# A mixture-of-experts layer whose first expert matrices stay in SBUF and are copied per slot by VectorE

## The diff under test

All eight w1 matrices are loaded once by one DMA of 2 MB into `context`, whose 4096 columns they fill, as soon as L1 no longer needs it. `expert_w` shrinks to `expert_b`, which holds only the biases; the load per slot is then 132 columns in place of 644, into a ring of 7. For each slot VectorE reads the expert's number into a register and copies the expert's 128x512 block out of `context` into a ring of four places, three iterations ahead; TensorE waits for that copy as well as for the biases.

```diff
-WEIGHT_RING = 9
+BIAS_RING = 7
+COPY_RING = 4
@@
-        def slot_w1(slot):
-            return expert_block(slot)[:, 0:HID]
+        bias_ring = shared[:, 6 * HID:6 * HID + BIAS_RING * BW].rearrange("p (n f) -> p n f", f=BW)
@@
+        copy_homes = (q_one[:, 0, 2:4, :], shared[:, 4 * HID:6 * HID].rearrange("p (n f) -> p n f", f=HID))
+
+        def slot_w1(slot):
+            return copy_homes[slot % 2][:, slot // 2 % 2, :]
@@
-        expert_w = nc.dram_tensor("expert_w", (NE + 1, P, HID + BW), F32).ap()
+        expert_b = nc.dram_tensor("expert_b", (NE + 1, P, BW), F32).ap()
@@ sync
                 for first, last, of in ((0, NE, slice(0, NE)), (NE, NE + 1, slice(NE - 1, NE))):
-                    table = expert_w[first:last]
-                    sp.dma_start(table[:, :, 0:HID], A["L2_ffn_w1"][of]).then_inc(S("w_table"), 16)
@@ sync, after L1
+                sp.dma_start(context[:, :].rearrange("d (e f) -> d e f", e=NE),
+                             A["L2_ffn_w1"].rearrange("e d f -> d e f")).then_inc(S("w1_in"), 16)
@@ sync, each slot
-                    past(sp, "G_yo", s_no - WEIGHT_RING + 1)
+                    past(sp, "G_yo", s_no - BIAS_RING + 1)
                     name, landed = weights_in(s_no)
                     past(sp, name, landed)
-                    sp.dma_start(expert_block(s_no),
-                                 expert_w[bass.ds(row // REGION - part * (NE + 1), 1)].rearrange("e d f -> (e d) f")
+                    sp.dma_start(slot_biases(s_no),
+                                 expert_b[bass.ds(row // REGION - part * (NE + 1), 1)].rearrange("e d f -> (e d) f")
                                  ).then_inc(S(name), 16)
@@ tensor, before the w1 matmuls of slot t + 1
+                        pe.wait_ge(S("G_w1"), t + 2)
@@ vector
+                def copy_w1(slot):
+                    if slot % NS_PART == 0:
+                        dve.wait_ge(S("R_slots"), slot // NS_PART + 1)
+                    past(dve, "G_hp", slot - COPY_RING + 1)
+                    e = dve.value_load(expert_int[0:1, slot:slot + 1], min_val=0, max_val=NE - 1)
+                    dve.tensor_copy(slot_w1(slot), context[:, bass.ds(e * HID, HID)]).then_inc(S("G_w1"), 1)
+
+                dve.wait_ge(S("w1_in"), 16)
+                dve.wait_ge(S("t_s2"), 2 * 2 * NT)
+                copy_w1(0)
                 gates_of(0)
                 for t in range(-2, NS + 1):
                     if t in ROUTE_BEFORE:
                         iteration(ROUTE_BEFORE[t])
+                    if live(t + 3, NS):
+                        copy_w1(t + 3)
```

More of the change, by code:

```diff
@@ L123, in gated_layers, with slot_biases @@
         switch_b = sb("switch_b", [P, NE])
[L124 to L131, removed]
-        def slot_w1(slot):
-            return expert_block(slot)[:, 0:HID]
+        bias_ring = shared[:, 6 * HID:6 * HID + BIAS_RING * BW].rearrange("p (n f) -> p n f", f=BW)
+        def slot_biases(slot):
+            return bias_ring[:, slot % BIAS_RING, :]
         def slot_b1(slot, c):
-            return expert_block(slot)[:, HID + c:HID + c + 1]
+            return slot_biases(slot)[:, c:c + 1]
         def slot_b2(slot):
-            return expert_block(slot)[:, HID + NC:HID + BW]
+            return slot_biases(slot)[:, NC:BW]
         returned = (k_one[:, 0, :, :].rearrange("p i f -> p (i f)"), context[:, 0:NT_PART * P])
@@ L520, in _ @@
                 for first, last, of in ((0, NE, slice(0, NE)), (NE, NE + 1, slice(NE - 1, NE))):
-                    table = expert_w[first:last]
-                    sp.dma_start(table[:, :, 0:HID], A["L2_ffn_w1"][of]).then_inc(S("w_table"), 16)
-                    sp.dma_start(table[:, :, HID + NC:HID + BW],
+                    sp.dma_start(expert_b[first:last, :, NC:BW],
                                  A["L2_ffn_b2"][of].unsqueeze(1).broadcast_to([last - first, P, P])
@@ L526, in _ @@
                     for e in range(first, last):
-                        sp.dma_start(expert_w[e, :, HID:HID + NC],
+                        sp.dma_start(expert_b[e, :, 0:NC],
                                      A["L2_ffn_b1"][min(e, NE - 1)].rearrange("(c p) -> p c", p=P),
@@ L548, in _ @@
                 sp.wait_ge(S("t_s2"), 2 * 2 * NT)
-                sp.wait_ge(S("w_table"), 16 * (NE + 5))
+                sp.wait_ge(S("w_table"), 16 * (NE + 3))
                 for s_no in range(NS):
```

## What the kernel has to compute

```python
def _L2_ffn_ref(x, switch_w, switch_b, w1, b1, w2, b2):      # E, F = 8, 512; d = 128
    t = x.reshape(-1, d)
    route_prob = jax.nn.softmax(t @ switch_w + switch_b, axis=-1)
    route_prob_max = jnp.max(route_prob, axis=-1)
    routes = jnp.argmax(route_prob, axis=-1)
    out = jnp.zeros_like(t)
    for e in range(8):
        h = jax.nn.gelu(t @ w1[e] + b1[e])
        y = h @ w2[e] + b2[e]
        out = jnp.where((routes == e)[:, None], y, out)
    return (out * route_prob_max[:, None]).reshape(b, s, d)

x = x + jnp.tanh(g_ffn[2]) * _L2_ffn_ref(_layernorm(x, axis=-1), ...)
```

## Where the time went without the edit

| | |
|---|---|
| median of 3 runs | 1074.28 us (1070.13 to 1077.54) |
| span of the profiled execution | 1082.4 us |
| PE busy | 913.5 us (84%) |
| DVE busy | 743.3 us (69%) |
| ACT busy | 684.9 us (63%) |
| POOL busy | 468.1 us (43%) |
| chain that ended last | PE 61%, DVE 22%, issue 8%, POOL 3%, ACT 3%, DMA 2% |
| loads of `expert_w` blocks | 46, 322.0 KB each |

### Its profile

How to read it: one execution, slowest core, us unless ns; L and a number is a source line. 1 busy time by engine, 2 the same in 40 slices (tenths; PEclk the granted TensorE clock), 3 DMA queues, 4 the chain that set the end, 5 groups by cost and what they waited for, 6 DMA issues and landing times.

```text
span 1082.4 us, 29166 instructions
## 1 busy us (share of the span) xinstructions
PE 913.5 (84%) x9573; PEld 567.0 (52%) x9573; DVE 743.3 (69%) x2005; ACT 684.9 (63%) x1499; POOL 468.1 (43%) x999
## 2 busy tenths in 40 slices
PE   2898888995667856689999989878999899999898
PEld 2744444442345523334555544678864445454698
DVE  2667767765996979967888886337527776666344
ACT  3556666654875656667777764545676677775466
POOL 5422357671124523410144434668651258885200
PEclk9999989996667957799999999999999999999999
DMA  6977677636799997000000000866820001110011
GB/s 175 166 87 100 51 96 86 81 49 135 178 135 165 162 164 94 1 1 2 2 6 12 16 12 12 232 173 188 259 66 22 2 3 41 41 42 2 9 35 36
DMA packets 300444, 84.95 MB, mean 78 GB/s; under 512 B 211930, under 2 KB 287098, under 8 KB 300315
## 3 DMA queue, kind: packets, MB, share of 16 engines
q1 hardware_dynamic: 293962, 67.11, 38.3%
q0 software_dynamic: 5488, 15.88, 4.5%
q10 hardware_dynamic: 864, 0.27, 0.1%
HBM read 50.70 MB, written 35.51 MB: 80 GB/s over the span
## 4 chain that ended last, share of the span: by engine, by line
PE 61%; DVE 22%; issue 8%; POOL 3%; ACT 3%; DMA 2%; SPq 1%; DVEq 0%; ACTq 0%; POOLq 0%
PE bank L1284 16%; DVE nmax L1744 8%; PE bank L1316 7%; PE bank L1406 3%; PE bank L1298 3%; PE bank L1650 3%; PE bank L1642 3%; PE bank L1608 3%; PE bank L1596 3%; DVE small L1926 2%; PE bank L1287 2%; PE bank L1415 2%; PE bank L1274 2%; DVE stats L1679 1%; DVE q_one L1958 1%
## 5 line engine op out<-in xcount | busy, mean ns | idle before, releaser
L1744 DVE TENSOR_REDUCE nmax<-bank 128x8 f32<-128x1024 f32 x192 | 234.8, 1223 | 124.7 <-PE bank L1287 123.2
L960 ACT ACTIVATE probs_space<-bank 128x1024 f32<-128x1024 f32 x192 | 196.5, 1023 | 148.6 <-PE bank L1298 147.6
L1284 PE MATMUL bank<-q_one,k_all 32*128 32x512 f32 x768 | 218.1, 637 | 29.9 <-DVE nmax L1744 26.5
L1287 PE MATMUL bank<-k_one,q_all 32*128 32x512 f32 x768 | 217.4, 640 | 2.2 <-DVE nmax L1744 0.9
L1316 PEld LDWEIGHTS bank<-probs_space,vals 128*32 128x32 f32 x3072 | 73.0, 110 | 123.6 <-issue 122.8
L1316 PE MATMUL bank<-probs_space,vals 128*32 128x128 f32 x3072 | 125.6, 282 | 0.2 <-ACT probs_space L960 0.2
L1284 PEld LDWEIGHTS bank<-q_one,k_all 32*128 32x128 f32 x768 | 62.0, 185 | 59.2 <-issue 57.3
L647 POOL TENSOR_TENSOR var_b<-stats 128x8 f32<-128x8 f32 (+3 forms) x33 | 7.4, 223 | 175.2 <-DVE stats L1679 173.9
L722 POOL CAST nmax_parts<-nmax 128x16 bf16<-128x16 f32 x64 | 12.6, 196 | 160.9 <-DVE nmax L1744 145.5
L970 ACT ACTIVATE k_one<-k_all,one_head 128x512 f32<-128x512 f32 x96 | 68.9, 722 | 20.8 <-DVE k_all L1768 19.3
L1298 PE MATMUL bank<-nmax_one,ones_bf 12*128 12x512 bf16 x384 | 78.6, 381 | 0.0
(11 more groups left out here) (290 smaller groups left out, 2229.4 us busy)
## 6 DMA issues: line engine op xcount, KB each, us to landing
expert_rows<-zeros SPq DMA_DIRECT2D x8, 2322.0 KB, 38.4
context<-expert_w SPq DMA_DIRECT2D x31, 322.0 KB
k_one<-expert_w SPq DMA_DIRECT2D x15, 322.0 KB
late<-_L_ffn_down_weights_dram POOLq DMA_DIRECT2D x9, 512.0 KB, 5.4
late<-in_L_ffn_up_weights_dram POOLq DMA_DIRECT2D x9, 512.0 KB, 4.0
q_one<-expert_rows SPq DMA_DIRECT2D x46, 64.5 KB
q_scratch<-late SPq DMA_DIRECT2D x8, 256.0 KB
v_scratch<-moe_w SPq DMA_DIRECT2D x8, 256.0 KB
```

The costliest lines, as they stand in the source:

```text
L960: act.activation(probs[:, 2 * g:2 * g + 2, :, :].rearrange("k g i q -> k (g i q)"), bank_pair[1][:, :, :].rearrange("k g f -> k (g f)"), A ...
L1284: pe.matmul(bank[2 + s], group(k_all, u, 2 * g + s), group(q_one, u, 2 * g + s), start=not masked, stop=False)
L1287: m = pe.matmul(bank[s], group(q_all, v, 2 * f + s), group(k_one, v, 2 * f + s), start=not masked, stop=True)
L1744: dve.tensor_reduce(nmax[:, u % 2, 0, :].rearrange("q (g i) -> q g i", i=HG)[:, 2 * g:2 * g + 2, :], bank_pair[0][:, :, :].rearrange("q g ...
```

## On the chip

The edit cost 0.86% of the run time.

The changed kernel takes 1083.13 us (median of 9 runs, 1080.18 to 1090.41) against 1074.28 us before: a ratio of 1.0086, 95% interval 1.0062 to 1.011. It is slower by about 9 us where the sum of the prediction had 3 us. The time lies inside the range forecast and on the forecast side of no change, and within the 1% that was held likeliest, though the interval reaches just past 1%.

The account below looks back on a forecast made before the run. The prediction took TensorE to set the pace in most of the 46 slots, and VectorE where it builds the masks. Its terms summed as 1074.3 - 3 + 6 = 1077.3 us, range 1064 to 1090 us.

Parts of the forecast that it names:

- the sum of the prediction: Whole kernel: 1074.3 us before, minus 3 us for removed transfers, plus 6 us for VectorE's additions, 1077.3 us.
- the range forecast: Whole kernel: predicted time 1077 us, with a range of 1064 to 1090 us.
- the 1% that was held likeliest: Whole kernel: within 1% of the time before, chance 0.62; faster by over 1% 0.15, slower by over 1% 0.23.
- TensorE sets the pace in most slots: In most of the 46 slots TensorE leads, busy 8.94 of 10 us; the 322 KB blocks mostly land in time.
- The removal gives 3 us: In the slots, without block transfers: first slots' rows land a little sooner and some queueing goes, 3 us gained.
- A slot costs VectorE 0.75 us more: Per slot on VectorE: a 128x512 copy of about 0.45 us and a register read estimated at 0.3 us.
- The additions hide behind VectorE's waits for TensorE: Beside TensorE-bound slots VectorE's additions, 35 us in all, hide: its sum with b2 waits for TensorE 33.7 us.
- Six mask slots pay 4.5 us: While VectorE builds the masks, busy 8.85 of 10 us, additions do not hide: six slots times 0.75 us, 4.5 us.
- The table slots and the slots with the head of the next attention pay 1.5 us: Slot-table slots and slots carrying the head of L3: VectorE's additions may give 1.5 us more.
- The strong way to slower: Copies often meet GpSimd's sums: 1.2 us per slot's addition, about 1090 us; slower by over 1% had chance 0.23.

## Review

### Why the prediction was right in direction and too small in size

The main cause of the measured 1083.1 us against 1074.3 us is that VectorE, to which the change gives a block copy and a register read for each of 46 slots, becomes slower than TensorE where it has other work beside a slot: around the last iteration of the routing, at the second slot table and behind the masks. It takes both: with copies and reads taken out the kernel took 1075.5 us (1.0019 of the time before, interval 0.999 to 1.0049), with copies alone 1074.9 us (1.0016, 0.9985 to 1.0047), with reads alone 1074.9 us (1.0014, 0.9988 to 1.0041), with both 1083.1 us (1.0086, 1.0062 to 1.011). Added to the old kernel with its transfers untouched, and with copies that nobody waits for, both together gave 1081.7 us (1.0072, 1.0043 to 1.0102).

The unchanged kernel was traced twice. Its first traced execution was a long one (span 1082.4 us); what follows compares with the second (1072.5 us). From one sum with b2 (`early<-`) to the next is one slot of VectorE. First the kernel before, where VectorE catches up and where it waits for TensorE (start, duration, engine, line):

```profile
709.31 0.29 DVE L2114 TENSOR_TENSOR early<-bank,context 128x128 f32<-128x128 f32 x1
...
709.78 0.29 DVE L2114 TENSOR_TENSOR early<-bank,context 128x128 f32<-128x128 f32 x1
...
715.00 0.29 DVE L2114 TENSOR_TENSOR early<-bank,context 128x128 f32<-128x128 f32 x1 [0.30 <-PE bank L1608]
...
716.89 0.29 DVE L2114 TENSOR_TENSOR early<-bank,k_one 128x128 f32<-128x128 f32 x1 [0.53 <-PE bank L1608]
```

Then the kernel with copies from a fixed block and no read, and the changed kernel, both where VectorE runs without waiting for another engine:

```profile
740.39 0.29 DVE L2126 TENSOR_TENSOR early<-bank,k_one 128x128 f32<-128x128 f32 x1 [0.29 <-issue]
740.60 0.42 DVE L2103 COPY k_one<-context 128x512 f32<-128x512 f32 x1
740.93 0.15 DVE L2117 SCALAR_TENSOR_TENSOR slot_row<-q_one,unused_row 128x1 f32<-128x1 f32 x1
741.12 0.16 DVE L2119 TENSOR_TENSOR slot_row_int<-slot_row,q_one 128x1 int32<-128x1 f32 x1
741.20 0.29 DVE L2126 TENSOR_TENSOR early<-bank,k_one 128x128 f32<-128x128 f32 x1
```

```profile
745.84 0.29 DVE L2126 TENSOR_TENSOR early<-bank,k_one 128x128 f32<-128x128 f32 x1
...
746.60 0.43 DVE L2103 COPY q_one<-context 128x512 f32 x1 [0.47 <-issue]
...
746.94 0.15 DVE L2117 SCALAR_TENSOR_TENSOR slot_row<-q_one,unused_row 128x1 f32<-128x1 f32 x1
747.13 0.16 DVE L2119 TENSOR_TENSOR slot_row_int<-slot_row,q_one 128x1 int32<-128x1 f32 x1
747.21 0.29 DVE L2126 TENSOR_TENSOR early<-bank,k_one 128x128 f32<-128x128 f32 x1
```

A slot costs VectorE 0.47 us in the kernel before, 0.81 us with the copy alone and 1.37 us with copy and read. With the read alone it is 0.92 us:

```profile
742.42 0.29 DVE L2122 TENSOR_TENSOR early<-bank,k_one 128x128 f32<-128x128 f32 x1
743.07 0.16 DVE L2113 SCALAR_TENSOR_TENSOR slot_row<-q_one,unused_row 128x1 f32<-128x1 f32 x1 [0.35 <-issue]
...
743.34 0.29 DVE L2122 TENSOR_TENSOR early<-bank,k_one 128x128 f32<-128x128 f32 x1
```

TensorE takes 1.9 us for a slot, so in a plain slot all of these fit. In an iteration that also builds the second slot table, VectorE has another 1.1 us or so to do. With the copy alone that makes 1.95 us, still about TensorE's pace, as the sums of three such slots show:

```profile
709.34 0.29 DVE L2126 TENSOR_TENSOR early<-bank,k_one 128x128 f32<-128x128 f32 x1
...
711.29 0.29 DVE L2126 TENSOR_TENSOR early<-bank,k_one 128x128 f32<-128x128 f32 x1
...
713.25 0.29 DVE L2126 TENSOR_TENSOR early<-bank,k_one 128x128 f32<-128x128 f32 x1
```

In the changed kernel the same slots are 2.6 us apart, since the read is added, and VectorE stands idle for 0.76 us at it behind the table's operations, against 0.47 us in a plain slot:

```profile
713.87 0.29 DVE L2126 TENSOR_TENSOR early<-bank,k_one 128x128 f32<-128x128 f32 x1
...
716.50 0.29 DVE L2126 TENSOR_TENSOR early<-bank,k_one 128x128 f32<-128x128 f32 x1
...
719.09 0.29 DVE L2126 TENSOR_TENSOR early<-bank,k_one 128x128 f32<-128x128 f32 x1
```

From the start of the operation ahead it is 0.76 us in a plain slot too (746.60 - 745.84). In the code VectorE waits for the end of a table operation before it goes on to the read, and does not wait for the sum with b2, so there the read can run beside the sum. Behind the last table operation, which has no such wait and takes 0.17 us, it stands idle for 0.57 us. That fits; no run takes the waits away.

TensorE follows VectorE in these slots. In four of five slots from 712 to 722 us its weight load for w1 starts 0.22 us after the end of the copy that it needs, although the profile puts its wait down to ScalarE:

```profile
718.43 0.43 DVE L2103 COPY k_one<-context 128x512 f32 x1 [0.76 <-PE bank L1596]
...
719.08 0.97 PEld L1596 LDWEIGHTS bank<-xn,k_one 128*128 128x128 f32 x8 [0.60 <-ACT xn L1148]
```

The waits that the profile does put down to a copy lie behind the table, among the masks and shortly after (us in total, times, longest):

```profile
PE bank L1596 <- DVE k_one L2103: 7.9, 4, 2.9
```

Each of these four follows a copy that ran beside a GpSimd operation and took 2.0 to 2.1 us. The kernel with copies and no read has waits of this kind too:

```profile
PE bank L1596 <- DVE q_one L2103: 2.8, 2, 1.9
```

It waited another 1.9 us for sums with b2, and the kernel before waited 4.8 us for such sums and for no copy, so these waits grew by about 3 us only.

Step by step:

- *TensorE sets the pace in most slots, so removing the w1 part of the block loads, 12 MB, is worth little.* Right. Without these loads, and without copies and reads, the whole kernel was not measurably faster (1.0019, interval 0.999 to 1.0049).
- *The removal gives 3 us, by an earlier start and less queueing.* Not found: the interval just given leaves room for 1 us of gain. The first transpose comes 6.1 to 6.2 us after the slot table in all eight traces. The only place found where a load cost something is slots 32 to 34 of the second trace before, where the first finished rows are fetched back: they took 7.6 us, and 4.2 to 5.1 us in all other traces. TensorE waited there for a slot's rows, and behind the wait its clock fell: the granted clock was 0.50, the lower level of 1.2 GHz, from 761 to 763 us, and the eight matmuls of w1 took 1.91 us where they had taken 1.06 us just ahead:

```profile
759.08 0.33 PE L1588 MATMUL bank<-ident,q_one 128*128 128x128 f32 x1 [1.92 <-DMA q_one<-expert_rows]
759.24 1.06 PE L1596 MATMUL bank<-xn,k_one 128*128 128x128 f32 x8
...
761.88 1.91 PE L1596 MATMUL bank<-xn,context 128*128 128x128 f32 x8
```

  The first trace of the unchanged kernel (4.6 us for these slots) and the unchanged kernel with copies and reads added (4.4 us) had all block loads and no such loss, so it is no gain that the change can be counted on to give.
- *A slot costs VectorE 0.75 us more.* It is 1.37 - 0.47 = 0.90 us. The copy was put at 0.45 us and adds 0.34 (0.81 - 0.47). The read, put at 0.3 us without a row to price it, adds 0.45 by itself (0.92 - 0.47) and 0.56 beside the copy (1.37 - 0.81).
- *The additions hide behind VectorE's waits for TensorE, 33.7 us in all.* That figure was the wait of one of the two forms of the sum; with the other it was 49.1 us. The total says nothing of how much of it lies in the slots that fill up, and that was not read.
- *Six mask slots pay 4.5 us.* Slots 16 to 23 paid 3.3 us (24.6 against 21.3 us), but not as forecast. From the sum of slot 15 to that of slot 21, between which the mask operations lie, it was 21.9 against 21.5 us: VectorE's longer work took the place of a wait of 3.7 us for GpSimd. The two slots behind paid 3.1 us (4.9 against 1.7 us), where VectorE used to catch up (one slot took 0.5 us), and where now a one-column operation of 0.15 us was stretched to 2.27 us beside a GpSimd sum.
- *The table slots and the slots with the head of the next attention pay 1.5 us.* This is the step that failed. Slots 9 to 16 paid 5.7 us (19.5 against 13.9 us). Of these, 3.0 us lie in the four slots of the table, and 2.5 us in the two slots just before, around the last iteration of the routing, which the forecast did not price. There VectorE waits 3.5 us for GpSimd before the change and 4.1 us after it, and then has to catch up at 1.37 us a slot instead of 0.47. The forecast took a window of this stretch, with VectorE busy 4.63 of 10 us, for one with room. What has to be compared is VectorE's work of one iteration, 1.1 us or more of table beside 1.37 us, with TensorE's 1.9 us. The slots behind 34, with the head of the next attention, paid 0.1 us.
- *The strong way to slower is that copies meet GpSimd's sums, 1090 us.* The collisions are there, and TensorE now waits at them (a copy of 2.12 us, TensorE idle 2.09 us). Measured by the mean length of the slots' own small operations and copies, they lost 6.7 and 10 us in the two traces before, 9.7 us with copies alone, 10.3 us with reads alone and 11 us in the changed kernel. The kernels with copies alone and with reads alone were not measurably slower than the one before, so this loss by itself does not make the 9 us; which operation is hit changed with the change.

The sum was 1074.3 - 3 + 6 = 1077.3 us. By the second trace before and the trace after it is +0.3 up to slot 9, +5.7 for slots 9 to 16, +3.3 for 16 to 23, +1.6 for 23 to 32 and -3.0 behind, in all 7.8 us (127.3 against 119.5 us; the terms are rounded) of the measured 9. The last two terms are not shown to belong to the change: in slots 23 to 32 the kernel with neither copy nor read took 18.2 us, hardly less than the 18.7 us of the changed one, and -3.0 is the wait and the lower clock just shown, a loss of that one trace. The clock does not make the 9 us: over the whole executions it was 0.932 and 0.931.

Left open: the spans of the two traces differ by 11.2 us, 3.4 of them outside the slots, where all eight traces range over 4.6 us (951.8 to 956.4 us, the latter in the changed kernel and in the first trace of the unchanged one); and why the kernel with neither copy nor read, whose slots were 2.4 us shorter in its trace, was not faster as a whole. The size of one stage in a single trace is good to a few microseconds only. Leaving 14 reads out of the iterations with the last of the routing, the table and the masks brought the kernel to 1078.5 us (1.0034, interval 1.001 to 1.0059), most of what leaving out all 46 brought; at slot 16 its trace had won 4.4 us on the changed kernel, at the last slot 4.9 us.

### What to carry to other kernels

Work moved to an engine "with idle time" is paid where that engine's work of one iteration crosses the pace of the engine that leads: add up one iteration's operations, with the gaps between them, in each kind of iteration, and compare with the leader's period; the busy share of a window that mixes them hides it. Look also at where the engine catches up after a wait, since each added operation slows the catching up. Two additions may each cost nothing measurable (here 1.0016 and 1.0014) and together cost 1.0086, so test them apart and together before blaming one. A register read that feeds an address has to be priced as time in which the engine does nothing. An operand that becomes a new wait of the leading engine takes over the collisions of the engine that makes it; here that is not shown to cost anything, since copies that nobody waits for gave 1.0072 as well.

### What the runs showed of the hardware

- A register read in VectorE's stream is a load of 305 ns (median) and register arithmetic of 190 ns in its queue, with VectorE idle for 0.47 us before the next operation in a plain slot and for 0.76 to 0.88 us behind a table or mask operation whose end the code waits for. The Trainium skill puts the floor of such a load at about 600 ns ("DMA: Bandwidth & Descriptors", section "Latency and other measured facts"); the records here are shorter, 299 to 557 ns, and the measurement decides.
- TensorE makes the same read once per slot, with a record of about 300 ns, and shows no gap for it: its matmuls of w1 and w2 follow each other, 1.9 us for a slot.
- VectorE's copy of 128x512 took 0.43 us alone and 2.12 us beside a GpSimd sum of 1.75 us.
- The load of 2 MB into SBUF, issued at 388.5 us and landed 25.1 us later, beside other transfers (mean DMA share 1.27 in the window from 375 to 400 us, before and after the change), left nothing that the comparison can see: the kernels that have it and lack copies or reads took 1.0014 to 1.0019 of the time before.
